# Graph attention on one core: one-hot targets from edge places spread by TensorE, and two blocks finished together

**Profiler page.** How to read it: one execution, slowest core, us unless ns; L and a number is a source line. 1 busy time by engine, 2 the same in 40 slices (tenths; PEclk the granted TensorE clock), 3 DMA queues, 4 the chain that set the end, 5 groups by cost and what they waited for, 6 DMA issues and landing times. The chain is left out here.

```text
span 4446.7 us, 58830 instructions
## 1 busy us (share of the span) xinstructions
PE 2794.7 (63%) x18074; PEld 2572.4 (58%) x18075; DVE 3090.5 (70%) x7364; ACT 1029.7 (23%) x971; POOL 2741.1 (62%) x2657
## 2 busy tenths in 40 slices
PE   2565656566545565555567465766667657996688
PEld 2565646555534555455556365656656546896566
DVE  3777767777776766666665477777777767997445
ACT  2222222222221222222221121221211213442000
POOL 3777777777627777777772377777777742554000
PEclk7665656565667777777778777877777768998799
DMA  4454444444334445554542455656556533451353
GB/s 108 96 113 99 108 99 97 106 95 111 89 78 118 127 127 136 140 136 136 135 127 80 104 149 145 157 143 153 149 147 154 144 95 93 114 116 37 147 138 91
DMA packets 170486, 526.46 MB, mean 118 GB/s; under 512 B 61894, under 2 KB 88866, under 8 KB 157435
## 3 DMA queue, kind: packets, MB, share of 16 engines
q1 hardware_dynamic: 71532, 297.92, 27.3%
q0 software_dynamic: 95296, 224.30, 19.6%
q10 hardware_dynamic: 3432, 1.61, 0.1%
HBM read 456.16 MB, written 67.48 MB: 118 GB/s over the span
## 5 line engine op out<-in xcount | busy, mean ns | idle before, releaser
L554 POOL DMA_INDIRECT e21G<-table,e21src x858 | 856.4, 998 | 392.2 <-issue 257.8
L554 POOL DMA_INDIRECT e0G<-table,e0src x858 | 863.9, 1007 | 340.1 <-issue 249.8
L1469 POOL DMA_INDIRECT t1G<-table,t1idx x806 | 790.7, 981 | 328.6 <-issue 242.5
L1542 PE MATMUL t1psW<-t1CO,t1G 128*128 128x192 f32 x1612 | 426.0, 426 | 315.3 <-issue 296.9
L1542 PEld LDWEIGHTS t1psW<-t1CO,t1G 128*128 128x128 f32 x1612 | 361.6, 253 | 323.1 <-issue 303.4
L578 PE MATMUL e21psQ<-Q,e21OT 121*128 x1716 | 412.1, 407 | 120.0 <-ACT e21OT L609 44.8
L578 PEld LDWEIGHTS e21psQ<-Q,e21OT 121*128 121x128 f32 x1716 | 400.0, 326 | 131.6 <-issue 86.9
L571 PE MATMUL e0psQ<-Q,e0OT 121*128 x1716 | 398.7, 371 | 78.5 <-ACT e0OT L609 42.4
L571 PEld LDWEIGHTS e0psQ<-Q,e0OT 121*128 121x128 f32 x1716 | 396.6, 325 | 84.0 <-issue 84.0
L2208 POOL TENSOR_TENSOR e22Z<-e22Z,e22C 121x847 f32<-121x847 f32 (+1 forms) x104 | 200.2, 1957 | 257.4 <-ACT e22Z L2200 257.4
L594 PE MATMUL e21psA<-e21G,e21O 128*121 128x145 f32 x1716 | 275.5, 332 | 106.1 <-DVE e21G L835 106.1
(11 more groups left out here) (423 smaller groups left out, 5432.1 us busy)
## 6 DMA issues: line engine op xcount, KB each, us to landing
e0dstb<-in_dst_p SPq DMA_DIRECT2D x27, 1996.5 KB
e21dstb<-in_dst_p SPq DMA_DIRECT2D x27, 1996.5 KB
e22C<-counts SPq DMA_DIRECT2D x26, 1487.0 KB
llC<-planes SPq DMA_DIRECT2D x52, 743.5 KB
Q<-in_type_p SPq DMA_DIRECT2D x62, 416.0 KB
counts<-X SPq DMA_DIRECT2D x13, 1487.0 KB
planes<-SKIP SPq DMA_DIRECT2D x26, 743.5 KB
counts<-RES SPq DMA_DIRECT2D x13, 1487.0 KB
```

The lines of the kernel that those rows point to most:

```text
L554: nc.gpsimd.indirect_dma_start(out=G[:, u, t, 0:width], out_offset=None, in_=table, in_offset=bass.IndirectOffsetOnAxis(ap=src[:, u, t:t + ...
L1469: nc.gpsimd.indirect_dma_start(out=G[:, q % 2, t, :], out_offset=None, in_=table, in_offset=bass.IndirectOffsetOnAxis(ap=idx[:, q * GT + t ...
L1542: mmi = nc.tensor.matmul(psW[:, k % 2, 0:WIN * NBAS], G[:, q % 2, t, :], CO[:, k % 2, i].rearrange("p b w -> p (b w)"), start=(i == 0), st ...
```

**Old kernel.**

| | before |
|---|---|
| median of 3 runs | 4447.06 us (4443.07 to 4447.44) |
| profiled execution, its own time | 4448.53 us |
| span of the profiled execution | 4446.7 us |
| PE, PEld busy | 2794.7 us (63%), 2572.4 us (58%) |
| DVE busy | 3090.5 us (70%) |
| ACT busy | 1029.7 us (23%) |
| POOL busy | 2741.1 us (62%) |
| moved by DMA | 526.46 MB, mean 118 GB/s |

**Computes.**

```python
# first layer (e0); n = 3125 nodes
alpha = a_src[src_a] + a_dst[dst_a] + a_edge          # per edge, 4 heads
alpha = jnp.where(alpha > 0, alpha, 0.2 * alpha)
amax = jax.ops.segment_max(alpha, dst_a, num_segments=n)
alpha = jnp.exp(alpha - amax[dst_a])
denom = jax.ops.segment_sum(alpha, dst_a, num_segments=n)
out = jax.ops.segment_sum((alpha / (denom[dst_a] + 1e-16))[:, :, None] * h[src_a], dst_a, num_segments=n)
y = layernorm(out + bias + x) * ln_gamma + ln_beta    # then relu, + x, layernorm again
# third layer, first half (e21): alpha = einsum('ehc,ehc->eh', q[dst], k[src]) / sqrt(ch), 8 heads of 16,
# the same softmax over the edges of a target, then the sum of weight * v[src]
```

**Patch.** The load of the repeated targets is gone. VectorE writes the places of the next step's edges in their block into `local` [128, 33]; TensorE transposes it, ScalarE copies it to bf16 (`DT`, [33, 128]), and TensorE spreads each of its rows to 121 partitions with a bf16 matmul against `pick`, four tiles to a PSUM bank, two banks in turn. ScalarE squares each bank's distances into `OT`, whose layout is now tile by tile ([121, 33, 128]), and one operation ends the one-hot. On TensorE this stands between the transposes of the carry and the sums of the step. In `e0` the block's totals are copied to `two`, and after both steps of a pair `finish_blocks` works on both blocks at once. The products with the edge attributes get two buffers.

```diff
-            bufs = [(dst3, "dst_p"), (dstb, "dst_all")]
+            bufs = [(dst3, "dst_p")]
...
+            def spread_targets(s, first=False):
+
+                if not first:
+                    pe.wait_ge(S["distance_taken"], s * NG)
+                pe.wait_ge(S["local_ready"], s + 1)
+                pe.sem_inc(S["pe_waited"], 1)
+                nc.tensor.transpose(psD[0:T, 0, 0:128], local[:], g["eye"][:]).then_inc(S["local_turned"], 1)
+                pe.wait_ge(S["local_taken"], s + 1)
+                for b, tiles in enumerate(BATCH):
+                    if b >= 2:
+                        pe.wait_ge(S["distance_taken"], s * NG + (b - 1))
+                    for j, t in enumerate(tiles):
+                        mmi = nc.tensor.matmul(psD[0:BN, b % 2, j * 128:(j + 1) * 128], pick[:, t, :], DT[:], start=True, stop=True)
+                    mmi.then_inc(S["picked"], 1)
+                pe.sem_inc(S["pe_waited"], 1)
...
-                    onehot = OT[:].rearrange("d (p t) -> d t p", t=T)
...
-                            mmi = nc.tensor.matmul(psQ[:, u, t * QW:(t + 1) * QW], onehot[:, t, :],
+                            mmi = nc.tensor.matmul(psQ[:, u, t * QW:(t + 1) * QW], OT[:, t, :],
...
                     mmi.then_inc(S["carry_turned"], 1)
+                    spread_targets(s + 1)
                     pe.wait_ge(S["sums_free"], s + 1)
...
+            def take_local(s):
+                act.wait_ge(S["local_turned"], s + 1)
+                nc.scalar.copy(DT[:], psD[0:T, 0, 0:128]).then_inc(S["local_taken"], 1)
+
             def one_hot(s):
-
-                act.wait_ge(S["edges_in"], s * (16 * n_in) + 16 * n_in)
-                nc.scalar.activation(OT[:], dstb[:], ACT.Square, bias=g["off_t"][0:BN, bass.ds(s, 1)], scale=2.0).then_inc(S["squared"], 1)
-                act.wait_ge(S["squared"], s + 1)
+                for b, tiles in enumerate(BATCH):
+                    n = len(tiles)
+                    act.wait_ge(S["picked"], s * NG + (b + 1))
+                    nc.scalar.activation(OT[:, tiles[0]:tiles[0] + n, :].rearrange("d t p -> d (t p)"), psD[0:BN, b % 2, 0:n * 128],
+                                         ACT.Square, bias=less[:], scale=2.0).then_inc(S["distance_taken"], 1)
+                act.wait_ge(S["distance_taken"], s * NG + NG)
+                act.sem_inc(S["act_waited"], 1)
                 nc.scalar.activation(OT[:], OT[:], ACT.Relu, bias=one[:], scale=-1.0).then_inc(S["targets_ready"], 1)
...
                     s = i * 2 + u
+                    take_local(s + 1)
                     act.wait_ge(S["diff_ready"], s + 1)
                     nc.scalar.activation(G[:, u, :, wo:wo + H].rearrange("p t h -> p h t"), A[:], ACT.Exp).then_inc(S["weights_done"], 1)
-                    act.wait_ge(S["ends_turned"], s + 1)
                     one_hot(s + 1)
...
+            def finish_blocks(i):
...
+                V.tensor_tensor(fd[:], two[:, :, plain:plain + 4], wide(fm[:]), ALU.mult)
+                dr()
+                V.tensor_tensor(fn[:], fn[:], fd[:], ALU.add)
+                dr()
...
+                V.tensor_tensor(fy[:], fy[:], bc(aff[:, 0, :].unsqueeze(1), [BN, 2, D]), ALU.add)
+                dr()
+                for u in range(2):
+                    V.tensor_tensor(fy[:, u, :], fy[:, u, :], q(g["X"], u, 0, D), ALU.add)
+                dr()
+                norm(fy[:], i, 2)
...
                     for h in range(4):
-                        V.tensor_tensor(pr[:], attr[:], bc(we[:, h:h + 1, :], [128, T, 13]), ALU.mult)
+                        V.tensor_tensor(pr[:, h % 2], attr[:], bc(we[:, h:h + 1, :], [128, T, 13]), ALU.mult)
+                        if h:
+                            V.tensor_reduce(G[:, u, :, GW - 6 + h:GW - 5 + h].rearrange("p t a -> p (t a)"), pr[:, 1 - h % 2], AX.X, ALU.add)
                         dve.drain()
...
+            def distances(s):
+
+                dve.wait_ge(S["edges_in"], s * (16 * n_in) + 16 * n_in)
+                V.tensor_scalar(local[:], dst3[:, 1:T + 1], g["base_t"][:, bass.ds(s, 1)], 200.0, ALU.subtract, ALU.min).then_inc(S["local_ready"], 1)
...
                     V.tensor_copy(TI[:, 5, :], bc(rb[:, T:T + 1], [128, H])).then_inc(S["ends_ready"], 1)
+                    distances(s + 1)
                     dve.wait_ge(S["ends_turned"], s + 1)
...
                     if gat:
-                        finish_block(s, i, u, blk)
+                        V.tensor_copy(two[:, u, :], ST[:])
                     else:
                         V.tensor_copy(RES[:, bass.ds(blk, 1), 0:NC].rearrange("p a f -> p (a f)"), ST[:])
+                if gat:
+                    dve.drain()
+                    finish_blocks(i)
```

More of the change, by code:

```diff
@@ L458, in attention_pass @@
         dst3 = sb("dst3", [128, T + 2], I32)
-        dstb = sb("dstb", [BN, CH], I32)
         dstf = sb("dstf", [128, T + 2])
-        OT = sb("OT", [BN, CH])
+        OT = sb("OT", [BN, T, 128])
+        local = sb("local", [128, T])
+        DT = sb("DT", [T, 128], BF16)
+        pick = sb("pick", [T, T, BN], BF16)
+        less = sb("less", [BN, 1])
         O = sb("O", [128, T, BN])
@@ L486, in attention_pass @@
             we = sb("we", [128, 4, 13])
-            pr = sb("pr", [128, T, 13])
+            pr = sb("pr", [128, 2, T, 13])
             aff = sb("aff", [BN, 3, D])
[L489 to L495, removed]
+            two = sb("two", [BN, 2, NC])
+            fs = sb("fs", [BN, 2, 8])
+            fd = sb("fd", [BN, 2, 4])
+            fx = sb("fx", [BN, 2, 4])
+            fn = sb("fn", [BN, 2, 4])
+            fe = sb("fe", [BN, 2, 8])
+            fy = sb("fy", [BN, 2, D])
+            ft = sb("ft", [BN, 2, D])
+            fm = sb("fm", [BN, 2])
+            fv = sb("fv", [BN, 2])
+            fc = sb("fc", [BN, 2])
             xo = sb("xo", [BN, 2, D])
@@ L499, in attention_pass @@
         psT = ctx.enter_context(nc.psum_tensor(name + "psT", [128, 2, 512], F32))
-        psB = ctx.enter_context(nc.psum_tensor(name + "psB", [128, 512], F32))
+        psD = ctx.enter_context(nc.psum_tensor(name + "psD", [128, 2, 512], F32))
         names = ("waited", "rows_wanted", "scores_made", "edges_in", "edges_used", "slots_free", "spread_ready", "spread_free", "targets_ready", "ends_ready",
-                 "ends_turned", "carry_ready", "carry_turned", "diff_ready", "weights_done", "values_ready",
+                 "ends_turned", "local_ready", "local_turned", "local_taken", "picked", "distance_taken", "carry_ready", "carry_turned", "diff_ready", "weights_done", "values_ready",
                  "sums_done", "sums_free", "merge_ready", "merge_done", "pe_waited", "consts", "squared", "one_set", "act_waited", "exp_wanted", "exp_made", "root_wanted", "rooted", "row_ready")
@@ L507, in attention_pass @@
         sources_in = [sem(f"sources_in{u}") for u in range(2)]
-        n_in = 3 if gat else 2
+        n_in = 2 if gat else 1
         block = ctx.enter_context(nc.Block())
@@ L532, in _ @@
                     sp.wait_ge(S["edges_used"], s + 1)
-                    sp.wait_ge(S["targets_ready"], s + 1)
                     sp.sem_inc(S["waited"], 1)
@@ L559, in _ @@
         def _(pe):
+            def spread_targets(s, first=False):
[12 more added lines that the diff above has]
+                pe.sem_inc(S["pe_waited"], 1)
             pe.sem_inc(S["slots_free"], 2 * NG)
+            spread_targets(0, True)
             with pe.Fori(0, g["n_pairs"](pe)) as i:
@@ L576, in _ @@
                         for j, t in enumerate(tiles):
-                            mmi = nc.tensor.matmul(psQ[:, b % 3, j * QW:(j + 1) * QW], onehot[:, t, :],
+                            mmi = nc.tensor.matmul(psQ[:, b % 3, j * QW:(j + 1) * QW], OT[:, t, :],
                                                    Q[:, bass.ds(blk, 1), 0:QW].rearrange("p a f -> p (a f)"), start=True, stop=True)
@@ L587, in _ @@
                     for k in range(2):
-                        mmi = nc.tensor.transpose(psB[:, k * H:(k + 1) * H], LR[:, k, :], g["eye"][0:H, 0:H])
+                        mmi = nc.tensor.transpose(psT[:, 1, 256 + k * H:256 + (k + 1) * H], LR[:, k, :], g["eye"][0:H, 0:H])
                     mmi.then_inc(S["carry_turned"], 1)
+                    spread_targets(s + 1)
                     pe.wait_ge(S["sums_free"], s + 1)
@@ L603, in _ @@
         def _(act):
+            def take_local(s):
+                act.wait_ge(S["local_turned"], s + 1)
+                nc.scalar.copy(DT[:], psD[0:T, 0, 0:128]).then_inc(S["local_taken"], 1)
             def one_hot(s):
-                act.wait_ge(S["edges_in"], s * (16 * n_in) + 16 * n_in)
-                nc.scalar.activation(OT[:], dstb[:], ACT.Square, bias=g["off_t"][0:BN, bass.ds(s, 1)], scale=2.0).then_inc(S["squared"], 1)
-                act.wait_ge(S["squared"], s + 1)
+                for b, tiles in enumerate(BATCH):
[5 more added lines that the diff above has]
+                act.sem_inc(S["act_waited"], 1)
```

(121 more changed lines are left out.)

**Effect.** New time over old: 0.9878, so faster.

The changed kernel takes 4391.23 us (median of 4 runs, 4390.51 to 4394.14) against 4446.26 us before: a ratio of 0.9878, 95% interval 0.9866 to 0.9891. That is 55 us faster. The profiled execution took 4394.14 us, its span is 4392.3 us.

What follows compares the result with a forecast made beforehand. Both passes were taken to run close to GpSimd's gather pace; in e0 steps of 37 and 48 us make 85 a pair, under GpSimd's 86, gaining 24 of 33 us, e21 unchanged: 4423 us, range 4398 to 4465.

Steps and rivals of the forecast that it cites:

- Faster, by 23 us, with a range down to 4398 us: Whole kernel: predicted 4423 us, range 4398 to 4465 us; chance of faster by over 0.2% was 0.66.
- GpSimd's waits, 33 us over the pass, are nearly all that can be won: In e0 GpSimd waits for sums that free its slots, about 33 us over 26 steps: nearly all the change can win.
- The view of one step: Terms came from timeline rows: e0's finish 13.4 us a step on VectorE, squares 3.78 us, e21's gather wait 3.63 us.
- The forecast of 85 us for a pair: In e0, two steps together were to take 85 us after the change, just under GpSimd's 86.
- The finish of two blocks: 17 us: In e0 on VectorE, finishing two blocks together was estimated at 17 instead of 27 us.
- Spreading read tile by tile: about 11 us: TensorE's spreading, 15.3 us a step with weights read with a stride, was expected to take about 11 us.
- The squares in turn with TensorE at 0.7 us a batch: The squares, 3.78 us in one, become nine in turn with TensorE, at an estimated 0.7 us each.
- First step 37 us, second 48: In e0, the first step of a pair was to take about 37 us and the second 48 us.
- The joint finish wins 10 us a pair on VectorE: In e0, finishing both blocks together was to cost VectorE 17 instead of 27 us for two blocks.
- `e0` becomes bound by the gathers: With a pair at 85 us against GpSimd's 86, e0 was to gain most of 33 us, say 24.
- `e21` does not change: In e21 later sums push VectorE back about 3.6 us, which its wait for the gather just holds: no change.
- Slower, at 1 us a batch, 4530 us: If ScalarE and TensorE turns take 1 us a batch, sums start 8 us late: about 4530 us; chance of slower 0.20.

**Why the prediction was right in its direction and wrong in its size.**

The main cause of the 55 us is that the loop of VectorE in the first pass became short enough not to be fetched again. Before, VectorE fetched its instructions again in each pair of steps (about five packets of 8.2 KB) and stood still 4.03 us at the turn of the loop; after, there is no fetch between 200 and 1150 us and 0.64 us of idle time. Of the difference, 0.7 to 0.9 us is a register load that the change moved elsewhere, by the idle time that the other step of the pair had for it. With 100 tiny memsets added to the changed kernel in a place where VectorE idles anyway, the fetches came back, the idle time at the turn rose from 0.64 to 3.27 us, and the kernel took 4434.5 us, by its ratio to before (0.9971 against 0.9878) 41 us more, three quarters of the 55 us. Only VectorE's program was touched, so the fetches are VectorE's. With 30 memsets it took 4384.8 us (0.9868), nothing more. With the joint finish alone (both blocks of a pair finished by one set of operations) the kernel took 4405.3 us (0.9902 of before), and with the joint finish and 100 memsets 4440.9 us (0.9993). The Trainium skill ("Runtime: NRT & Kernel Launch", section "Instruction fetch mechanics") describes such a thing: an instruction memory of 32 KiB for most engines, and a fetch, which holds up execution, when a taken branch leads outside what that memory holds. The trace agrees in that about five packets, 5 x 8.2 = 41 KB, are fetched a pair, more than that memory holds, or none.

Point by point:

- *Faster, by 23 us, with a range down to 4398 us.* The direction held; the time, 4391 us, lies below the range and the gain is over double.
- *GpSimd's waits, 33 us over the pass, are nearly all that can be won.* This is the step that failed. While VectorE falls behind, GpSimd fills its two slots and does not wait, although VectorE is the slower of the two; its waits show only the part after the slots are full. Before the change, the score of the first step came 7.0 us after the step's last gather and that of the eleventh 35.6 us after it, where the distance stayed; until 400 us no wait of GpSimd was longer than the ordinary 0.3 us. What can be won is the difference of the paces: 91.0 us a pair for VectorE against 86.2 us for 66 gathers (in the changed kernel, where they never wait, all 858 start within 1118.8 us), 12.5 x 4.8 = 60 us from the first to the last score. 56.8 us of it came. From the first gather to the last score 60.9 us went. Of these the gathers gave 34.9 us, close to the 33 us of the forecast; the other 26 us came because the last score followed the last gather's start by 9.4 us in place of 35.4.
- *The view of one step.* The rows came from one step of a pair, which takes 44.2 us, and two such are 88.4 us. The other step takes 47.1 us, for the idle time at the turn of the loop, and the mean of a pair was 91.0 us. The forecast of 85 us for a pair after the change was near the measured 86.5 us; what was missing was the pair before, 91.0 us, which the forecast never added up, and the fetches were no term of the sum.
- *The finish of two blocks: 17 us.* Right: 441.77 to 459.08 us, 17.3. *Spreading read tile by tile: about 11 us.* Right: 11.37 us. *The squares in turn with TensorE at 0.7 us a batch.* Right: two batches every 1.46 us. *First step 37 us, second 48.* 37.7 and 48.4 to 49.3. Each of these terms was sized well from the rows, and yet the largest term was none of them.
- *The joint finish wins 10 us a pair on VectorE.* It does, 26.8 to 17.3 us, but the first step then waits 8.43 us for TensorE's spreading. With 100 memsets in that wait, which bring the fetches back, the kernel with the joint finish alone was no faster than before (0.9993, interval 0.9983 to 1.0002).
- *`e0` becomes bound by the gathers.* Nearly: a pair took 86.5 us against 86.2 us for its gathers. But between 200 and 1150 us VectorE never waited for gathered rows; its own chain, with the wait for the spreading in it, still set the pace.
- *`e21` does not change.* Nearly: 5.4 us less from first gather to last sum, which matches the gathers, 990 in place of 998 ns each, 849.4 in place of 856.4 us in all. VectorE's wait for gathered rows, which was to hold the later sums, did hold them: it fell from 112.1 us (of the 1060 us from 2560 us on, before) to 16.6 us (of the 1060 us from 2500 us on, after), and the pass got no longer. Why a gather became 8 ns shorter stays open.
- *Slower, at 1 us a batch, 4530 us.* This was the right danger. With batches of 1.147 us in place of 0.679, in the run with the strided layout, the kernel took 4581 us, with 4 us of longer spreading a step in it; the two were not tried apart.

The removal of the repeated load, 110 MB of 526, together with the spreading by TensorE and without the joint finish, left the time where it was (4447.5 us, 0.9996 of before).

What stays open: the size at which the loop stops fitting lies between 449 and 481 listed instructions, but no run shows how many instructions of the machine's program one listed instruction becomes, so no figure in bytes is given for it. That it is the size of the loop that counts, and not where the loop lies in the program, is what all eight kernels agree with; but no run moved the loop without changing its size.

**What to carry to other kernels.**

Where a group of rows is an average over an unrolled loop, look at each copy of the step, the one at the turn of the loop above all; several us of "issue" that end in no event, together with packets on the instruction queue, meant here that the engine fetched its loop again in every turn. Shortening that engine's loop body then paid in one step and independently of what the instructions do, and code that was added in idle time cost as much. And where a producer works ahead into buffers, its waits understate what a faster consumer can win: compare the two paces over the whole pass.

**What the runs showed of the hardware.**

- VectorE's idle time at the turn of its loop in `e0` was 0.63 to 0.64 us with 419, 423 and 449 listed instructions, and 3.27 and 3.40 us with 519 and 523, so 2.6 to 2.8 us more; stops of 0.3 to 0.4 us stood elsewhere in the loop. With 481 and 485 it was 4.03 and 4.39 us, with a register load in it (0.94 and 0.72 us in the other step). The packets were about five a turn (51 or 53 in 950 us) or none.
- A TensorE weight load of 121 x 128 in float32, read with a stride of 33 elements, took 303 to 330 ns (median 326). The same read contiguously took 186 to 338 ns, with a median of 333 in `e0` and of 192 in `e21`; the 66 of a step in `e0`, which follow each other faster than that, took 11.37 in place of 15.34 us.
- ScalarE wrote 121 x 512 values with a stride of 33 elements in 1.147 us, contiguously in 0.679 us.
- One-element memsets of VectorE follow each other every 2.60 / 91 = 0.029 us, half of the 0.059 us that each shows.
